# A binary residual block: image 1 loaded ahead of the first weights, whose signs are made in two halves

**Profiler page.** One profiled execution on the slowest core, in us unless ns is written; L12 is line 12 of the kernel. 1 busy time (PEld: TensorE's weight loads), 2 busy tenths in 40 slices (PEclk: granted clock), 3 DMA queues, 4 the chain that ended last, 5 costly groups with the idle time before them and its releaser, 6 DMA issues.

```text
span 156.9 us, 2339 instructions
## 1 busy us (share of the span) xinstructions
PE 142.1 (91%) x625; PEld 60.2 (38%) x625; DVE 142.7 (91%) x288; ACT 133.4 (85%) x150; POOL 98.0 (62%) x193
## 2 busy tenths in 40 slices
PE   7977799999899979999999999999999999999900
PEld 2223344434344424444444444444444434444300
DVE  2689999999999969999999999999999899997992
ACT  3427866899979999799999999999999999997860
POOL 0654721756489527893489439872889288927890
PEclk9999999999999999999999999999999999999995
DMA  5999999999999999469637855668366934693877
GB/s 151 305 418 414 387 399 411 410 382 394 277 380 417 307 267 367 161 119 334 194 140 134 291 114 243 139 233 187 140 196 186 281 143 150 148 316 57 353 285 298
DMA packets 12396, 41.31 MB, mean 263 GB/s; under 512 B 1504, under 2 KB 1504, under 8 KB 12384
## 3 DMA queue, kind: packets, MB, share of 16 engines
q1 hardware_dynamic: 10368, 34.35, 56.2%
q0 software_dynamic: 1872, 6.82, 22.6%
q10 hardware_dynamic: 144, 0.00, 0.1%
HBM read 17.57 MB, written 16.78 MB: 219 GB/s over the span
## 4 chain that ended last, share of the span: by engine, by line
PE 55%; DVE 19%; DMA 10%; issue 5%; POOL 4%; ACT 3%; SPq 1%; DVEq 1%; POOLq 0%; ACTq 0%
PE acc L739 31%; PE acc L721 16%; PE acc L700 9%; DVE bn L343 6%; DMA xs<-u 6%; DVE u L414 5%; DMA xs<-x 4%; DVE xs L437 2%; DVE diffs L388 2%; POOL xs L649 2%; ACT planes L286 1%; DVE stat L352 1%; DVE u L406 1%; ACT u L313 1%; ACT planes L271 1%
## 5 line engine op out<-in xcount | busy, mean ns | idle before, releaser
L739 PE MATMUL acc<-diffs,w_sign 128*128 128x512 bf16 x324 | 80.0, 383 | 0.8 <-DVE diffs L388 0.6
L649 POOL TENSOR_TENSOR xs<-xs,u 128x256 f32<-128x256 f32 x64 | 47.4, 773 | 22.3 <-DVE diffs L388 22.3
L739 PEld LDWEIGHTS acc<-diffs,w_sign 128*128 128x128 bf16 x324 | 30.8, 97 | 42.7 <-DVE diffs L388 4.0
L343 DVE BATCH_NORM_STATS2 bn<-xs 128x6 f32<-128x512 f32 x64 | 42.9, 679 | 3.4 <-DMA xs<-x 3.4
L721 PE MATMUL acc<-planes,w_sum 128*128 128x512 bf16 x162 | 44.5, 383 | 1.4 <-DVE u L414 1.4
L388 DVE TENSOR_TENSOR diffs<-planes 128x1088 bf16<-128x1088 bf16 x54 | 42.9, 794 | 2.4 <-ACT planes L286 2.0
L414 DVE SCALAR_TENSOR_TENSOR u<-acc,y_scale,xs 128x512 f32<-128x512 f32 x62 | 43.2, 738 | 1.6 <-DMA xs<-u 1.4
L271 ACT ACTIVATE planes<-xs,neg_mean 128x1024 bf16<-128x1024 f32 x32 | 36.9, 1154 | 3.8 <-POOL neg_mean L572 2.9
L313 ACT ACTIVATE u<-u,z_bias,rstd 128x1024 f32<-128x1024 f32 x31 | 38.5, 1242 | 0.9 <-DVE u L414 0.9
L286 ACT ACTIVATE planes<-acc,th_bias 128x1024 bf16<-128x1024 f32 x32 | 35.6, 1113 | 2.4 <-PE acc L700 1.5
L299 ACT COPY acc<-acc 128x512 f32<-128x512 f32 x50 | 29.4, 589 | 6.8 <-PE acc L721 6.8
(11 more groups left out here) (60 smaller groups left out, 44.3 us busy)
## 6 DMA issues: line engine op xcount, KB each, us to landing
xs<-x SPq DMA_DIRECT2D x31, 512.0 KB, 5.5
out<-xs SPq DMA_DIRECT2D x27, 512.0 KB, 3.1
xs<-u POOLq DMA_DIRECT2D x13, 512.0 KB, 5.7
out<-xs SPq DMA_DIRECT2D x10, 256.0 KB, 2.3
w_raw<-w SPq DMA_DIRECT2D x2, 384.0 KB, 6.3
xs<-x SPq DMA_DIRECT2D x2, 256.0 KB, 3.2
prm_sb<-prm ACTq DMA_DIRECT2D x1, 4.0 KB, 3.1
```

What stands on the lines that cost most here:

```text
L343: ins = nc.vector.bn_stats(bn6[:, i % BATCH, h, :], image(i)[:, half(h)])
L649: nc.gpsimd.tensor_tensor(xi, xi, u[:, i % BATCH, half(h, ADDS)], ALU.add).then_inc(out_ready, 1)
L739: ins = nc.tensor.matmul(sums[:, e, :], w_sign[:, l, e * KW + k, :], diffs[l][:, q, e, :, k:k + W], start=False, stop=(k == KW - 1), skip_ ...
```

**Old kernel.**

- time, median of 3 runs (lowest, highest): 158.41 us (158.38, 158.76)
- the profiled execution's own time: 158.7 us
- its span, first to last instruction: 156.9 us
- TensorE busy: 142.1 us, 91%
- VectorE busy: 142.7 us, 91%
- ScalarE busy: 133.4 us, 85%
- GpSimd busy: 98.0 us, 62%
- TensorE busy from 0 to 8 us / 8 to 16 / 16 to 24: 6.31 / 5.68 / 7.46 us
- TensorE busy from 64 to 128 us, in fours of 16 us: 15.99 / 16.00 / 15.98 / 16.00 us
- mean granted clock of TensorE: 0.989
- HBM read, written: 17.57 MB, 16.78 MB

**Task.**

```
out = pad(gn(x))                          # one row below, one column left and right
out = conv(sign(out), sign(w1))           # 128 -> 128 channels, 2x3 taps
out = relu(bn(out, gamma1, beta1, mean1, var1))
out = conv(sign(pad(out)), sign(w2))
out = relu(bn(out, gamma2, beta2, mean2, var2) + gn(x))
return x + out
```

**Change tried.** Image 1's load is issued ahead of the first weights'. ScalarE's first instruction is a sign of one column of the zeroed tile `warm` into a new tile `probe`; the signs of the first weights follow the signs of image 0 (step t = -1 of its loop) and come in two instructions, three taps each. The semaphore `w_signed` counts one more for it, and TensorE waits for the second half ahead of image 0's second group of taps. GpSimd makes image 1's negated mean two small instructions later.

```diff
@@ -75,6 +75,7 @@
         u = sb("u", [P, BATCH, PIX], F32)
         warm = sb("warm", [P, HALF], BF16)
         ones = sb("ones", [P, 1], BF16)
+        probe = sb("probe", [P, 1], BF16)
         prm_sb = sb("prm_sb", [P, 4, L], F32)
         neg_half = sb("neg_half", [P, BATCH], F32)
         neg_one = sb("neg_one", [P, 1], F32)
@@ -221,8 +222,9 @@
 
             sp.dma_start(xs[:, 0, half(0)], x_dram[0][:, half(0)]).then_inc(x_half, 16)
             sp.dma_start(xs[:, 0, half(1)], x_dram[0][:, half(1)]).then_inc(x_loaded[0], 16)
+            load(1)
             sp.dma_start(w_raw[:, 0], w[0]).then_inc(w_loaded[0], 16)
-            for j in range(1, BATCH):
+            for j in range(2, BATCH):
                 load(j)
             sp.dma_start(w_raw[:, 1], w[1]).then_inc(w_loaded[1], 16)
             for i in range(BATCH, B):
@@ -248,9 +250,16 @@
         @block.scalar
         def _(act):
             act.dma_start(prm_sb[:], prm).then_inc(prm_loaded, 16)
-            act.wait_ge(w_loaded[0], 16)
-            nc.scalar.activation(w_sign[:, 0], w_raw[:, 0], ACT.Sign).then_inc(w_signed, 1)
+            act.wait_ge(warm_set, 1)
+            nc.scalar.activation(probe[:], warm[:, 0:1], ACT.Sign)
             act.wait_ge(cleared, CLEARS)
+
+            def sign_w1():
+
+                act.wait_ge(w_loaded[0], 16)
+                for h in range(HALVES):
+                    taps = slice(h * KW, (h + 1) * KW)
+                    nc.scalar.activation(w_sign[:, 0, taps], w_raw[:, 0, taps], ACT.Sign).then_inc(w_signed, 1)
 
             def sign_w2():
 
@@ -317,6 +326,8 @@
                 threshold(t - 1)
                 seed(0, t)
                 sign(t + 1)
+                if t == -1:
+                    sign_w1()
                 if t == 0:
                     sign_w2()
                 seed(1, t - 2)
@@ -424,7 +435,7 @@
 
             def sum_taps(l):
 
-                dve.wait_ge(w_signed, l + 1)
+                dve.wait_ge(w_signed, HALVES + l)
                 nc.vector.tensor_tensor(w_sum[:, l], w_sign[:, l, 0:KW, :], w_sign[:, l, KW:TAPS, :], ALU.add).then_inc(w_summed, 1)
 
             def finish(i):
@@ -584,10 +595,10 @@
             then(nc.gpsimd.tensor_scalar(mag, mag, TINY, None, ALU.max))
             then(nc.gpsimd.tensor_tensor(inv, mag, neg_one[:], ALU.pow))
             then(nc.gpsimd.tensor_scalar(limit, shift1, inv, -1.0, ALU.mult, ALU.mult))
-            first_neg_mean(1)
 
             then(nc.gpsimd.tensor_scalar(never, shift1, 0.0, flat, ALU.is_le, ALU.mult))
             then(nc.gpsimd.tensor_scalar(never, never, 2 * Y_MAX, limit, ALU.mult, ALU.add))
+            first_neg_mean(1)
             then(nc.gpsimd.tensor_scalar(limit, never, 2 * Y_MAX, -2 * Y_MAX, ALU.min, ALU.max))
             then(nc.gpsimd.tensor_scalar(rnd, limit, ROUND, -ROUND, ALU.add, ALU.add))
             then(nc.gpsimd.tensor_scalar(over, rnd, limit, 0.5, ALU.is_gt, ALU.subtract))
@@ -696,6 +707,8 @@
                 rows = planes[0][:, i % SLOTS[0]]
                 pair = (rows[:, 0:HR], rows[:, EROWS:EROWS + HR], rows[:, 1:EROWS])[e:e + 2]
                 for g, row in enumerate(pair):
+                    if i == 0 and g == 1:
+                        pe.wait_ge(w_signed, HALVES)
                     for k in range(KW):
                         ins = nc.tensor.matmul(acc[0][:, i % 2, e, :], w_sign[:, 0, g * KW + k, :], row[:, :, k:k + W],
                                                start=(g + k == 0), stop=(g == 1 and k == KW - 1), skip_group_check=True)
```

**Outcome.** Change in run time: -1.3%.

| | before | after |
|---|---|---|
| time, median of 5 runs (lowest, highest), same chip | 158.41 us (158.38, 159.5) | 156.53 us (155.77, 157.02) |
| the profiled execution's own time | 158.7 us | 157.02 us |
| its span | 156.9 us | 155.1 us |
| TensorE busy, 0 to 16 us | 11.99 us | 11.94 us |
| TensorE busy, 16 to 32 us | 15.38 us | 15.93 us |

The kernel became faster by 1.3%: the ratio is 0.9868 (0.9829 to 0.9907), 1.88 us by the medians. That is more than the 1.1 us forecast, and the time lies under the range. The profiled execution is the slowest of the five. Ratios here leave out runs in a slower, disturbed state (of the kernels further on, two of four with the loads' order alone, the profiled one among them, and two of four without the probe), so a ratio need not be that of the medians beside it.

A forecast was written before the change was run, and what follows sets the result against it. The prediction took VectorE's statistics chain to set the start, with TensorE back to back later. It summed 158.4 - 1.29 (start) + 0.2 (lost overlap) = 157.3 us, range 156.8 to 158.4.

The forecast's parts named there:

- the 1.1 us forecast: Whole kernel: the forecast gain, 1.29 us at the start less 0.2 us for lost overlap, from 158.4 to 157.3 us.
- VectorE's idle time before image 1 goes, and 1.29 us with it: Start: image 1 lands at about 6.64, before VectorE is free; the idle 1.43 us go, and the chain gains 1.29 us.
- the limit at 9.39: VectorE's start: image 2's place in the queue stays, so its statistics start at 9.39, not at 9.25 us.
- TensorE's start on image 0 lies off the path: TensorE begins image 0 at about 8.7 instead of 8.36 us, harmless because image 2's products wait for image 2's signs.
- the expected loss: Change without the probe: table load of 1.28 us ahead of image 0's signs, expected to lose 0.4 to 0.7 us.
- the parts beside the load order cost nothing: Start: GpSimd's moved step and the probe's table load lie beside VectorE's chain; no term in the sum.
- the accumulating transfer was forecast to go out and land about 1.1 us earlier: GpSimd's transfer issued at 46.71, for which VectorE waits until 56.35: issued after compute, so about 1.1 us earlier.
- the lost overlap: Whole kernel: a term of 0.2 us added back to the time, against the 1.29 us gain.
- The rival that was named: Accumulation lands at 56.35 however early issued, transfers being full; time stays 158.4 us; chance of within 0.3%: 0.24.

**Why the prediction fell short: the start was close, the transfer was not.**

**The cause of the gain.** VectorE, which works through a fixed list, stood idle for 1.43 us ahead of image 1's moments because image 1 came behind 384 KB of weights; with image 1 loaded first the idle time is 0.18 us, and its chain of statistics, which leads to TensorE's products of image 2, runs earlier. With all of the change kept, but the weights loaded ahead of image 1 again, VectorE's idle time was back at 1.39 us and the time at 0.9969 (0.9935 to 1.0004) of the kernel before, where the change has 0.9868. Of the 1.88 us the start gives about 1.0, by the estimate below. The rest comes at GpSimd's accumulating transfer of image 3, issued near 46 us, for which VectorE waits near 55: it goes out with the earlier start and then lands earlier still.

**That VectorE's idle time before image 1 goes, and 1.29 us with it: right in mechanism, close in size.** In the profiled execution of the change image 2's moments started 1.55 us earlier, but up to 0.30 of that came from the second half of image 0 landing sooner, which it also did in a run with the old order of loads. Over the five profiles with image 1 first they started at 9.13 to 9.71 us, mean 9.46; over the three with the weights first at 10.41 to 10.70, mean 10.60: 1.14 us. Image 1's landing still left 0.18 to 0.81 us of waiting in four of the five. Image 2's own landing, which the sum took for the limit at 9.39, was no limit in the change's profile, where a load that waits for it went out at 8.87 and the moments began at 9.13. In two of the other four it was: moments at 9.22 and 9.71, such a load at 9.21 and 9.71.

**That TensorE's start on image 0 lies off the path: right.** It was forecast at 8.7 and came at 8.38. Without the probe (ScalarE's first sign, of one zeroed column) it came at 9.52, and image 2's signs still waited 0.50 us for their mean; the expected loss did not show in the times.

**That the parts beside the load order cost nothing: no run speaks against it.** GpSimd's old order put back gave 0.9882 (0.9837 to 0.9927), not to be told from the change's 0.9868. Whether ScalarE's new order is needed stays open. With the load order alone, ScalarE held image 0's signs until 8.72 us, TensorE began at 10.00, and in that profile, with a granted clock of 0.50 from 10 to 12 us, it came to image 2 at 16.89, no sooner than before. But the ratio, 0.9897 (0.9786 to 1.0008), holds no gain and the whole gain alike, and one run took 156.18 us.

**The step that failed: the accumulating transfer was forecast to go out and land about 1.1 us earlier, with 0.2 us of the gain lost on the way.** It went out 1.54 us earlier and landed 1.77 us earlier in the profiled execution. Of the 0.68 us beyond the forecast (1.29 - 0.2 = 1.09), 0.25 are the earlier issue, 0.2 the lost overlap that did not come, and 0.23 a shorter flight, the time from issue to landing (9.41 instead of 9.64 us). Over the three profiles with the full gain at the start and free stores (the change, the change without the probe, the change with GpSimd's old order) it went out at 45.53 us on average and flew 8.7 us; in the kernel before and in the change with the loads' old order, at 46.57 and 9.9 us. So the landing moved by about 1.0 us of issue and about 1.1 us of flight. VectorE's wait for it fell from 1.35 and 1.79 us to 1.13, 0.20 and nothing. That this wait counts is shown: the kernel before with SyncE's stores held back until 57 us, and nothing of the change, has its transfer issued at the same 46.71 us, landed in 8.0 instead of 9.6 us, and takes 0.99 (0.9853 to 0.9946) of the time before. With the stores held back in the kernel before and in the changed one, the change is worth 157.28 - 156.27 = 1.01 us, close to the 1.1 forecast. That leaves some 0.9 of the 1.88 us to the transfer; it is an estimate, as VectorE still waited 0.66 us in the profile of the change with the stores held. The sum had kept the transfer's 9.64 us as a constant, and its term for lost overlap, 0.2 us, rested on no row and was not there. The change's profile is of its slowest run, 157.02 us; what made the others up to 1.25 us faster is in no trace.

**Why the flight shortens: shown in part.** With the old order of loads the transfer went out 0.30 us behind the first store in one profile and 0.10 us ahead of it in the other; with the change and its two variants 0.98 to 1.43 us ahead of it. In the stretch from 45.1 to 54.6 us of the changed kernel GpSimd's queue holds 27.7% and SyncE's 67.7% of the 16 DMA engines' time. The Trainium skill, page "DMA: Bandwidth & Descriptors", section "Issuing engines are not separate DMA queues", says that transfers started by ScalarE, SyncE or GpSimd run on the same 16 DMA engines and interleave; these shares agree. But with the stores held back the transfer still took 8.0 us in the kernel before and 8.9 in the changed one, and there 9.4 with stores. The stores are one reason for the flight; what else sets it, among the last loads and the next accumulation, was not separated. With one profile of each kernel, the means above have chance in them.

**The rival that was named, that the transfer lands at 56.35 us as before however early it goes out, is refuted:** it landed at 54.6 us or before in the change, in the change without the probe and in the change with GpSimd's old order.

**What to carry to other kernels.**

When a load that a fixed program waits for stands behind one that can wait, exchange them, and look at every engine that consumes either: here the order of loads alone put TensorE's start off from 8.36 to 10.00 us, and with ScalarE's order changed too it stayed at 8.38. A contended transfer further on is not a constant to be carried through the sum: ask which other transfers its new time of issue puts it ahead of or behind, and give its landing a range of its own, for it can hand back the gain or double it: a lead of 1.07 us at the start had become 2.44 us behind the transfer between one pair of profiles, and 1.10 had become 0.37 between another. Read the start from several executions before a few tenths of a microsecond are put down to a change.

**What was not expected of the hardware.**

- A 512 KB accumulating transfer, issued at the same 46.71 us, landed in 9.6 us with stores beside it and in 8.0 us with the stores held back until 57 us, in one profile each; between 64 and 140 us, by the DMA issues of the kernel before, the median was 5.3 us.
- Holding the stores back left the six runs of the kernel before within 0.6 us of each other (156.95 to 157.55); the six of the changed kernel with the same hold still spread over 1.25 us (155.74 to 156.99).
- The second half of image 0, the second thing loaded, had landed by 4.17 to 4.64 us in eight executions that differed in nothing ahead of it, by the issue of the load that waits for it. A few tenths at the start of one profile are not yet a change's work.
- A TensorE that had stood idle for 2.66 us had a granted clock of 0.50 (1.2 GHz) from 10 to 12 us in one execution; in another kernel's it kept 1.00 after 2.69 us.
